# A decoder layer on one core: six groups of steps cut from two tiles of 128 tokens at once to one tile at a time

## The edit

The steps t2S, t3S, x1T, t2X, t3X, x2T and ffn on TensorE, the copies of t2S, t2X, x1T and x2T on ScalarE, the sums, the clip, the statistics, their aggregation and the norms on VectorE, and the inverse roots of the norms on GpSimd are done for one tile at a time, and each tile has its own semaphore count. The product q still waits for both tiles. A t2, t3, x1T, x2T or ffn step takes two turns of the ring of banks with 256 columns each, where it took one with 512. The lists of all five engines are new; the list of SyncE and that of ScalarE are not shown, nor are the counts in SIGNALS (ln1_var, ln1_rstd, f_clip and their like go from 1 to 2 per batch).

```diff
 ORDER = {
...
     "PE": """
-kv:0@4 maxX:0@5 maxX:1@5 qkS:0@3 t2X@6 maxX:2@5 qkS:1@3 maxX:3@5 maxX:4@5 qkS:2@3 maxX:5@5 qkS:3@3 qkS:4@3 maxX:6@5
-t3X@6 qkS:5@3 maxX:7@5 qkS:6@3 maxX:8@5 qkS:7@3 maxX:9@5 qkS:8@3 maxX:10@5 maxX:11@5 qkS:9@3 qkS:10@3 maxX:12@5
-qkS:11@3 kv:1@4 maxX:13@5 x1T@4 maxX:14@5 maxX:15@5 pvS:0@3 mX@5 q@4 pvS:1@3 vT@2 maxS:0@2 qkX:0@5 qkX:1@5 t1S:0@3
-qkX:2@5 t1S:1@3 qkX:3@5 maxS:1@2 qkX:4@5 qkX:5@5 maxS:2@2 kvS@1 qkX:6@5 maxS:3@2 qkX:7@5 maxS:4@2 qkX:8@5 t2S@3
-qkX:9@5 maxS:5@2 qkX:10@5 maxS:6@2 qkX:11@5 maxS:7@2 maxS:8@2 kX@4 qkX:12@5 maxS:9@2 qkX:13@5 maxS:10@2 qkX:14@5
-qkX:15@5 pvX:0@5 qX@4 t3S@3 mS@2 x2T@6 pvX:1@5 ffn@6 qS t1X:0@5 t1X:1@5
+kvS@1 mS@2 t3S:1@3 pvX:1@5 x2T:0@6 qS kv:0@3 t1X:0@5 ffn:0@6 t1X:1@5 qkS:0@2 qkS:1@2 t2X:0@5 maxX:0@4 qkS:2@2 maxX:1@4
+maxX:2@4 t2X:1@5 qkS:3@2 qkS:4@2 maxX:3@4 qkS:5@2 maxX:4@4 qkS:6@2 t3X:0@5 qkS:7@2 maxX:5@4 maxX:6@4 maxX:7@4 qkS:8@2
+maxX:8@4 qkS:9@2 t3X:1@5 x2T:1@6 kv:1@3 maxX:9@4 x1T:0@3 maxX:10@4 qkS:10@2 maxX:11@4 qkS:11@2 maxX:12@4 x1T:1@3
+maxX:13@4 pvS:0@2 maxX:14@4 maxX:15@4 q@3 mX@4 pvS:1@2 ffn:1@6 vT@1 maxS:0@1 t1S:0@2 maxS:1@1 maxS:2@1 qkX:0@4 qkX:1@4
+qkX:2@4 maxS:3@1 t2S:0@2 qkX:3@4 t1S:1@2 maxS:4@1 qkX:4@4 qkX:5@4 maxS:5@1 qkX:6@4 t3S:0@2 qkX:7@4 maxS:6@1 maxS:7@1
+qkX:8@4 maxS:8@1 qkX:9@4 maxS:9@1 qkX:10@4 qkX:11@4 kX@3 qkX:12@4 maxS:10@1 qkX:13@4 t2S:1@2 qkX:14@4 qkX:15@4 pvX:0@4
+qX@3
 """,
...
     "DVE": """
-maxX:10@5 maxX:11@5 ln1@4 maxX:12@5 maxX:13@5 maxX:14@5 maxX:15@5 kSum@4 mX@5 kLow@2 stats2@6 qSum@4 maxS:0@2 aggr2@6
-t1S:0@3 setFfn@5 t1S:1@3 maxS:1@2 maxS:2@2 maxS:3@2 kN@4 maxS:4@2 maxS:5@2 maxS:6@2 maxS:7@2 setGamma@4 maxS:8@2
-fClip@7 maxS:9@2 kXRest@4 qN@4 maxS:10@2 fSum@7 ln2@6 stats3@7 aggr3@7 qXRest@4 kXLow@4 mS@2 kRest@1 ln3@7 qXLow@4
-sum1@3 stats1@3 aggr1@3 qLow@1 fBias@6 t1X:0@5 qRest t1X:1@5 maxX:0@4 maxX:1@4 maxX:2@4 maxX:3@4 maxX:4@4 maxX:5@4
-maxX:6@4 sum2@5 maxX:7@4 maxX:8@4 maxX:9@4
+sum1:1@3 qXLow@4 stats3:1@7 mS@2 kXLow@4 aggr3:1@7 ln3:0@7 kRest@1 stats1:1@3 aggr1:0@3 qRest setGamma@2 t1X:0@5
+aggr1:1@3 fBias:0@6 t1X:1@5 fClip:0@6 maxX:0@4 maxX:1@4 maxX:2@4 maxX:3@4 maxX:4@4 sum2:0@5 maxX:5@4 maxX:6@4 maxX:7@4
+stats2:0@5 sum2:1@5 maxX:8@4 ln1:0@3 ln1:1@3 aggr2:0@5 maxX:9@4 maxX:10@4 maxX:11@4 maxX:12@4 maxX:13@4 maxX:14@4
+maxX:15@4 kSum@3 setFfn@3 kLow@1 fSum:0@6 mX@4 stats2:1@5 ln3:1@7 aggr2:1@5 ln2:0@5 qSum@3 fBias:1@6 maxS:0@1 t1S:0@2
+maxS:1@1 maxS:2@1 maxS:3@1 maxS:4@1 t1S:1@2 maxS:5@1 sum1:0@2 maxS:6@1 kN@3 stats3:0@6 maxS:7@1 maxS:8@1 fClip:1@6
+aggr3:0@6 fSum:1@6 maxS:9@1 kXRest@3 qN@3 stats1:0@2 maxS:10@1 ln2:1@5 qLow qXRest@3
 """,
     "POOL": """
-rstd3@5 rstd1@1 vX:0@2 vX:1@2 mask:0 mask:1 mask:2 mask:3 mask:4 mask:5 rsK@1 rsQ@1 rstd2@3
+mask:5@1 rsK@2 rsQ@2 rstd2:1@4 rstd3:0@5 rstd1:0@1 vX:0@2 vX:1@2 rstd1:1@1 mask:0 mask:1 mask:2 rstd3:1@5 mask:3
+mask:4 rstd2:0@3
 """,
 }
...
+            def transpose_tile(step, t, b, src):
+                w = Use(step, t, b)
+                if w.n:
+                    pe.wait_ge(w.drained, w.n)
+                for c in range(DC):
+                    mm = pe.transpose(w[:, c * P:(c + 1) * P], src[:, t, c * P:(c + 1) * P], ident[:, :])
                 mm.then_inc(w.filled, 1)
...
             def t2(tag):
-                def step(b, k):
-                    for t in range(TT):
-                        source = Use("t1" + tag, t, b)
-                        pe.wait_ge(source.drained, source.n + 1)
-                    transpose_tokens("t2" + tag, b, on[tag])
+                def step(b, t):
+                    source = Use("t1" + tag, t, b)
+                    pe.wait_ge(source.drained, source.n + 1)
+                    transpose_tile("t2" + tag, t, b, on[tag])
                 return step
 
             def t3(tag, weights, loaded, n_loaded):
-                def step(b, k):
+                def step(b, t):
                     if b == 0:
                         pe.wait_ge(loaded, n_loaded)
-                    source = Use("t2" + tag, 0, b)
+                    source = Use("t2" + tag, t, b)
                     pe.wait_ge(source.drained, source.n + 1)
-                    project_tokens("t3" + tag, 0, b, onT[tag], weights, {0: 0, 1: D})
+                    project_tokens("t3" + tag, t, b, onT[tag], weights, {t: 0})
                 return step
...
-            def x1T_(b, k):
-                pe.wait_ge(signal["x1"], done(b, "x1"))
-                transpose_tokens("x1T", b, x1[b % 2])
+            def x1T_(b, t):
+                pe.wait_ge(signal["x1"], done(b, "x1", t + 1))
+                transpose_tile("x1T", t, b, x1[b % 2])
...
-            def x2T_(b, k):
-                pe.wait_ge(signal["x2"], done(b, "x2"))
-                transpose_tokens("x2T", b, x2)
-
-            def ffn(b, k):
+            def x2T_(b, t):
+                pe.wait_ge(signal["x2"], done(b, "x2", t + 1))
+                transpose_tile("x2T", t, b, x2)
+
+            def ffn(b, t):
                 if b == 0:
                     pe.wait_ge(ffn_set, 1)
-                source = Use("x2T", 0, b)
+                source = Use("x2T", t, b)
                 pe.wait_ge(source.drained, source.n + 1)
-                project_tokens("ffn", 0, b, x2T, wfT, {0: 0, 1: D})
+                project_tokens("ffn", t, b, x2T, wfT, {t: 0})
...
-            def copy_out(step, dst, product):
-                def emit(b, k):
-                    if b >= 1:
-
-                        before = Use(product, 0, b - 1)
+            def copy_out(step, dst, product, parts):
+                def emit(b, t):
+                    if b >= 1:
+
+                        before = Use(product, min(t, parts - 1), b - 1)
                         act.wait_ge(before.filled, before.n + 1)
-                    w = Use(step, 0, b)
+                    w = Use(step, t, b)
                     act.wait_ge(w.filled, w.n + 1)
-                    act.activation(flat(dst), w[:, :], ACT.Copy).then_inc(w.drained, 1)
+                    act.activation(dst[:, :, t * P:(t + 1) * P], w[:, 0:D].rearrange("p (c q) -> p c q", c=DC),
+                                   ACT.Copy).then_inc(w.drained, 1)
                 return emit
...
-            def sum1_(b, k):
-                w = Use("t3S", 0, b)
+            def sum1_(b, t):
+                w = Use("t3S", t, b)
                 dve.wait_ge(w.filled, w.n + 1)
                 dve.wait_ge(signal["x_res"], done(b, "x_res"))
                 if b >= 1:
-                    dve.wait_ge(signal["x1"], done(b - 1, "x1"))
-                dve.tensor_tensor(sum1[:, :, :].rearrange("p t d -> p (t d)"), w[:, :],
-                                  x_res[:, :, :].rearrange("p t d -> p (t d)"), ALU.add).then_inc(w.drained, 1)
-
-            def sum2_(b, k):
-                w = Use("t3X", 0, b)
+                    dve.wait_ge(signal["x1"], done(b - 1, "x1", t + 1))
+                dve.tensor_tensor(sum1[:, t, :], w[:, 0:D], x_res[:, t, :], ALU.add).then_inc(w.drained, 1)
+
+            def sum2_(b, t):
+                w = Use("t3X", t, b)
                 dve.wait_ge(w.filled, w.n + 1)
-                dve.wait_ge(signal["x1"], done(b, "x1"))
-                if b >= 1:
-                    dve.wait_ge(signal["x2"], done(b - 1, "x2"))
-                dve.tensor_tensor(sum2[:, :, :].rearrange("p t d -> p (t d)"), w[:, :],
-                                  x1[b % 2][:, :, :].rearrange("p t d -> p (t d)"), ALU.add).then_inc(w.drained, 1)
-
-            def fBias(b, k):
-                w = Use("ffn", 0, b)
+                dve.wait_ge(signal["x1"], done(b, "x1", t + 1))
+                if b >= 1:
+                    dve.wait_ge(signal["x2"], done(b - 1, "x2", t + 1))
+                dve.tensor_tensor(sum2[:, t, :], w[:, 0:D], x1[b % 2][:, t, :], ALU.add).then_inc(w.drained, 1)
+
+            def fBias(b, t):
+                w = Use("ffn", t, b)
                 dve.wait_ge(w.filled, w.n + 1)
                 if b >= 1:
-                    dve.wait_ge(signal["f_clip"], done(b - 1, "f_clip"))
-                dve.tensor_tensor(f2[:, :, :], w[:, :].rearrange("p (t d) -> p t d", t=TT),
-                                  fbias[:, :].unsqueeze(1).to_broadcast([P, TT, D]), ALU.add).then_inc(w.drained, 1)
-
-            def fClip(b, k):
-                source = Use("ffn", 0, b)
+                    dve.wait_ge(signal["f_clip"], done(b - 1, "f_clip", t + 1))
+                dve.tensor_tensor(f2[:, t, :], w[:, 0:D], fbias[:, :], ALU.add).then_inc(w.drained, 1)
+
+            def fClip(b, t):
+                source = Use("ffn", t, b)
                 dve.wait_ge(source.drained, source.n + 1)
                 if b >= 1:
-                    dve.wait_ge(signal["f_sum"], done(b - 1, "f_sum"))
-                dve.tensor_scalar(f3[:, :, :], f2[:, :, :], -CLIP, CLIP, ALU.max, ALU.min).then_inc(signal["f_clip"], 1)
-
-            def fSum(b, k):
-                dve.wait_ge(signal["f_clip"], done(b, "f_clip"))
-                if b >= 1:
```

(132 more changed lines are left out.)

## The program it belongs to

```python
def attn(x):                       # causal, one key and value head for 16 query heads
    qkv = x @ w_attn               # q: 256, k: 16, v: 16 columns
    y = softmax(mask(q @ k.T / 4)) @ v
    return y @ w_proj
def xattn(x, ctx):                 # 16 heads, keys and values from ctx
    q, k = rmsnorm(x @ Wq, q_gamma), rmsnorm((ctx @ Wkv)[k], k_gamma)
    return (softmax(q @ k.T / 4) @ v) @ Wproj
def ffn(x):
    w = where(weights >= 0, 1, -1)
    return clip((x @ w.T) * scale + bias, -100, 100)
x = layernorm(x + attn(x))
x = layernorm(x + xattn(x, ctx_1024))
x = layernorm(x + ffn(x))
```

## Baseline

| what | before |
|---|---|
| median of three runs | 703.37 us |
| profiled execution, its own time | 704.78 us |
| span of the profile | 703.1 us |
| TensorE (PE) busy | 645.2 us, 92% |
| VectorE (DVE) busy | 539.3 us, 77% |
| ScalarE (ACT) busy | 435.8 us, 62% |
| GpSimd (POOL) busy | 336.6 us, 48% |
| granted clock of TensorE, mean | 0.962 of full speed |

### Its profile

One profiled execution on the slowest core, in us unless ns is written; L12 is line 12 of the kernel. 1 busy time (PEld: TensorE's weight loads), 2 busy tenths in 40 slices (PEclk: granted clock), 3 DMA queues, 4 the chain that ended last, 5 costly groups with the idle time before them and its releaser, 6 DMA issues. The chain is left out here.

```text
span 703.1 us, 15837 instructions
## 1 busy us (share of the span) xinstructions
PE 645.2 (92%) x5488; PEld 450.0 (64%) x5488; DVE 539.3 (77%) x1160; ACT 435.8 (62%) x849; POOL 336.6 (48%) x306
## 2 busy tenths in 40 slices
PE   4789799999999999999999999999999999978682
PEld 3455466676768677776767676777767676545241
DVE  2463788878888988898988889888989898675814
ACT  2426386767768585857677685858576767645240
POOL 3216472644637372736445373727364555625101
PEclk9899999999999999999999999999999999998775
DMA  5043333332323233333323232333323231303000
GB/s 157 8 145 91 90 93 92 92 92 67 90 78 90 76 92 105 93 107 92 107 72 89 78 90 72 94 105 93 107 77 106 78 92 47 107 2 105 1 16 30
DMA packets 64511, 58.31 MB, mean 83 GB/s; under 512 B 9136, under 2 KB 64176, under 8 KB 64432
## 3 DMA queue, kind: packets, MB, share of 16 engines
q1 hardware_dynamic: 64432, 57.31, 29.1%
HBM read 14.81 MB, written 4.19 MB: 27 GB/s over the span
## 5 line engine op out<-in xcount | busy, mean ns | idle before, releaser
L854 DVE TENSOR_REDUCE peakX<-work 128x2 f32<-128x512 f32 x256 | 158.3, 682 | 9.3 <-PE work L446 9.2
L1077 POOL TENSOR_SCALAR_AFFINE_SELECT ptS<-ptS 128x512 f32<-128x512 f32 (+1 forms) x96 | 80.4, 844 | 145.7 <-ACT ptS L711 143.6
L719 ACT ACTIVATE ptX<-score 128x512 f32<-128x512 f32 x256 | 138.1, 620 | 12.1 <-PE score L488 11.0
L842 DVE TENSOR_REDUCE peakS<-work 128x2 f32<-128x512 f32 (+3 forms) x176 | 104.0, 634 | 14.6 <-PE work L432 14.6
L711 ACT ACTIVATE ptS<-score 128x512 f32<-128x512 f32 x192 | 103.0, 604 | 19.5 <-PE score L475 16.6
L488 PE MATMUL score<-qaX,kaX 98*128 98x256 bf16 x512 | 93.8, 287 | 11.1 <-DMA qaX<-negX 9.3
L1107 POOL TENSOR_SCALAR ve<-mv 128x2 f32<-128x2 f32 x48 | 15.7, 327 | 172.2 <-DVE mv L950 172.2
L446 PE MATMUL work<-kaX,qaX 96*128 96x256 bf16 x512 | 89.5, 273 | 5.1 <-DMA qaX<-q_parts 2.7
L1091 POOL TENSOR_TENSOR k_rsq<-k_msq,halfpow 128x32 f32<-128x32 f32 x16 | 87.2, 5451 | 2.6 <-POOL k_msq L1086 0.4
L1091 POOL TENSOR_TENSOR q_rsq<-q_msq,halfpow 128x32 f32<-128x32 f32 x16 | 86.9, 5431 | 2.3
L446 PEld LDWEIGHTS work<-kaX,qaX 96*128 96x128 bf16 x512 | 46.1, 97 | 52.1 <-issue 15.4
(11 more groups left out here) (115 smaller groups left out, 1196.4 us busy)
## 6 DMA issues: line engine op xcount, KB each, us to landing
qaS<-partS SPq DMA_DIRECT2D x96, 128.0 KB, 2.4
kaX<-k_parts SPq DMA_DIRECT2D x96, 128.0 KB, 2.4
qaX<-q_parts SPq DMA_DIRECT2D x96, 128.0 KB, 2.4
xT<-in_xT SPq DMA_DIRECT2D x16, 256.0 KB, 3.1
ctxT<-in_ctxT SPq DMA_DIRECT2D x16, 256.0 KB, 3.0
x_res<-in_x SPq DMA_DIRECT2D x16, 256.0 KB, 3.0
out<-x SPq DMA_DIRECT2D x16, 256.0 KB, 2.3
wkvx<-in_wkv SPq DMA_DIRECT2D x1, 512.0 KB, 6.6
```

What stands on the lines that cost most here:

```text
L719: act.activation(ptX[:, kt, h:h + 2, :].rearrange("p h q -> p (h q)"), score_of(b, "X", c)[:, :], ACT.Exp, scale=SCALE).then_inc(signal["e ...
L842: dve.tensor_reduce(peak["S"][:, 0:HC * BLOCKS].rearrange("p (x i) -> p i x", i=BLOCKS)[:, i, x:x + n], w[:, 0:n * keys].rearrange("p (j k ...
L854: dve.tensor_reduce(top[:, t, h:h + 2], w[:, :].rearrange("p (h k) -> p h k", h=2), AX.X, ALU.max).then_inc(w.drained, 1)
L1077: pool.affine_select(out=pt, in_=pt, compare_op=ALU.is_ge, fill=0.0, base=0, pattern=[[0, pairs], [QB, BLOCKS // 2], [0, DC], [1, QB]], ch ...
```

## A guess before measuring

TensorE was taken to bound the middle (494.00 of 500.00 us busy). With 4 us won at the end and no net change in start and middle, the forecast was 699 us, range 690 to 707.

## Measured

Change in run time: -0.53%.

The changed kernel takes 701.03 us (median of 17 runs, 697.84 to 702.61) where the kernel before takes 704.26 us (17 runs, 700.96 to 709.11) on the same chips. The ratio is 0.9947, with a 95% interval of 0.9929 to 0.9964: 0.0053 x 704.26 = 3.7 us less (the two medians alone lie 3.2 us apart).

A forecast was written before the change was run, and what follows sets the result against it.

The forecast's parts named there:

- the emptying of the kernel: Last 24 us, TensorE working only 9.35 us: one batch goes alone, each step waiting for both tiles; this can shrink.
- The size of the gain at the end: Last batch's chain: overlap of the two tiles plus shorter elementwise steps, less what the second tile adds; taken as 4 us.
- half of the two products: Last batch's two products, 2.85 and 3.79 us: half of each, 3.3 us, overlaps with what follows the other tile.
- 1 to 2 us of elementwise work: End of the kernel: halved elementwise steps of about 0.7 us give perhaps another 1 to 2 us.
- the second tile's part: End of the kernel: what the second tile adds behind the first, subtracted from the gain; no size of its own given.
- "No net change": Start and middle: 0.5 us won back in either may be lost to new handoffs, so no net change expected.
- The cost on the other engines: All batches: some 8 us more each on VectorE and ScalarE, 52 us more on GpSimd, all with room.
- The pause in every batch that could have made it slower: Longer in-order streams, GpSimd's first, delay norms: 0.6 us per batch, 10 us total, about 709 us; slower by over 0.3%: 0.25.

## Review

### Why the forecast was right, and which two of its sizes were off

**The main cause: the end.** The forecast said that the gain would lie in the emptying of the kernel, where the last batch goes alone from one engine to the next, because two tiles taken apart overlap there. That is what happened. When every batch kept its tiles apart but the last one was joined again after its second attention, the time went from 700.70 to 710.25 us, 9.55 us more and slower than the kernel before. The stretch from the last batch's scores of the second attention to the end took 39.05 us before, 31.73 and 32.47 us in two traces of the changed kernel, and 41.95 us with the last batch joined. The joined end is 2.9 us longer than the old one, in part because its halves still run one behind the other; it shows where the gain lies, not how large it is.

**The size of the gain at the end was set too low.** The forecast took 4 us: half of the two products (2.85 and 3.79 us), 1 to 2 us of elementwise work, less the second tile's part. The two traces show 7.3 and 6.6 us. What was missing is the clock. In the kernel before, the product ffn of the last batch took 3.78 us, against 1.99 us for the batch ahead of it: the granted clock over it was 0.50, 1.2 in place of 2.4 GHz, and a pause of 4.47 us stood ahead of the transposes in front of it. With TensorE's pauses filled with idle transposes the old kernel's last two products took 1.99 us each at a granted clock of 1.00, and with the transposes between them 3.1 us less than before; the whole kernel took 701.50 us against 703.36 us, a gain of 1.8 us with an interval of 0.3 to 3.4 us. So about 3.1 us of the old end were lost clock. The remaining 4.2 and 3.5 us that the change saves in the two traces are put down to overlap of the tiles; that share is a difference and was not measured by itself. It is close to the 4 us forecast, but in part by luck: 3.3 us of the forecast were half of two products at the lower clock, and at full clock half of them is 2.0 us. The change gets both shares: with the tiles apart no pause there is longer than 0.59 us from the second transposes on, and the granted clock from 682 to 692 us is 1.00. The sign was to be had beforehand: 2.85 and 3.79 us are two products of eight equal matmuls, and the granted clock of that stretch read 0.60. The Trainium skill, in "TensorE: Matmul & The Clock Gate", section "What's actually happening", says that a gate sets TensorE's clock to 1.2 or 2.4 GHz by how busy the engine has lately been; the run with the pauses filled agrees, its last product taking 1.99 us where the same product took 3.78 us.

**"No net change" in the start and the middle was wrong by some 3 us, in the start.** In three traces with the cut and the new lists the last stretch starts at 666.77, 664.55 and 665.23 us, on average 665.5 us; in two traces with the old lists and whole steps it starts at 664.05 and 660.75 us, on average 662.4 us. The 3.1 us more are not pauses: of the first 664.05 us the old kernel idled 664.05 - 621.09 = 43.0 us, and the changed one 666.77 - 624.74 = 42.0 us. TensorE's busy time for the same work is what grew, from 619.7 and 621.1 to 623.8 to 624.7 us. Most of it is there from the first batch on. Its first score of the second attention starts at 102.7, 101.9 and 101.1 us in the three, at 100.1 and 98.4 us in the two, on average 2.7 us later; from there to the last batch's first score the two groups take 563.6 and 563.2 us. Up to that first score the new list gives TensorE ten more instructions (558, not 548) and 79.2 to 80.0 us of work in place of 76.1 and 77.4 us. With the cut and the old lists it starts at 100.7 us, with the new lists and whole steps at 106.1 us. So the new order of the lists looks like the cause, more than the cut, but these are single traces, and which entries of the order cost the time stays open. It is luck that the two errors nearly cancel: about -7.0 + 3.1 = -3.9 us by the traces, -3.7 us by the timed runs, -4.4 us by the forecast.

**The cost on the other engines came, and cost nothing.** VectorE got 13.1 us more work in all and ScalarE 6.3 us, where 8 us each were forecast. GpSimd got 27.2 us and not 52 us: a norm's two operations take 854 ns on one column, 1079 ns on two. The forecast had put one column at the price of two.

**The pause in every batch that could have made it slower did not come,** since the middle idles 5.8 of 500 us as against 6.0 us. But it was a real danger, from another place than the one named, GpSimd. With the cut and the old lists the kernel took 774.98 us against 703.36 us. TensorE waited there 34.5 us in twelve pauses for a PSUM bank: a step cut in two takes two turns of the ring of four banks, and the sum that frees a bank stood too late in VectorE's list. The new lists do not gain by themselves either: without the cut they took 725.73 us. Cut and lists are worth something only together.

### What to carry to other kernels

In a pipeline of batches whose middle is full, look at the last batch's chain by itself: halving the pieces paid there twice, once by overlap and once because with no pause above 0.59 us TensorE stayed at full clock, and joining just the last batch again shows that the gain lies there. Compare the lengths of the same product in the middle and at the end before summing a chain; here 3.78 against 1.99 us at equal size was the clock, and it was part of the price. When a step is cut in two, count the turns of each buffer ring again and move the step that frees the buffer: where that was left out, twelve pauses cost 34.5 us.

### What was not expected of the hardware

- Added work made the kernel faster: with 52 transposes whose results nobody reads, the last batch's two products and the transposes between them took 3.1 us less, at a granted clock of 1.00 in place of 0.50 to 0.68, and the kernel 1.8 us less (0.3 to 3.4 us).
- Pauses in the middle cost more than their length. After a pause of 2.98 us, in the kernel with the cut and the old lists, the next 32 matmuls took 2.72 us in place of 1.93 us, and the mean granted clock ahead of the last stretch fell to 0.95.
- On GpSimd the power on 128x1 elements took 588 ns and on 128x2 752 ns, while on 128x32 it took about 5450 ns: the second column adds 164 ns, and 588 + 31 x 164 = 5672 ns comes close to the 32 columns' time. By these three sizes the price goes by columns beyond a start of some 424 ns, an estimate from the first two (588 - 164).
